# One branch over the skipped wide-path stages, and one merged VectorE product per batch in the counts sweep

## What was changed

It has two parts. First, the four stages ahead of `target_shares`, and the two behind the sums, stand each in one `with wide_stages(nc, k)`: all engines load the flag, and one branch of the whole program goes over all of these stages, their barriers and the clearing of their semaphores included. Inside, the stages no longer ask (`on_path` with None).

Second, the three weight products of a batch become one of 128 x 1200. The one-hots move into one buffer `hot`: its first block holds the unweighted keys of all three buffers, the next three the weighted keys of one buffer each. For that ScalarE writes the weights into `weights` in three rotated orders (one copy each, beside the smaller copy of `tab`), so that part s of buffer s is the first weight part, and TensorE turns seven columns into `pT` instead of five. The three matmuls of a window keep 100, 50 and 50 columns; the first one reads two blocks of `hot` that lie apart.

```diff
+@contextmanager
+def wide_stages(nc, k):
+    spread = nc.values_load(k.wide[0:1, 0:1], min_val=0, max_val=1)
+    with nc.If(spread > 0):
+        with nc.Block() as block:
+            @block.sync
+            def _(sp):
+                sp.nop()
...
+        yield
...
+def merged_hots(dve, k, low_hot, hot, s, tab, weights, of, hot0, seen):
+    n = of.stop - of.start
+    low = tab[:, 0, of].rearrange("p (h c) -> p h c", c=QW).unsqueeze(2)
+    key = tab[:, 1, of].rearrange("p (h c) -> p h c", c=PAIR).unsqueeze(2)
+    shape = [P, n // PAIR, KEYS, PAIR]
+    whole = [P, n // PAIR, PARTS, KEYS, PAIR]
+    dve.tensor_tensor(hot[:, 0, :, s], k.keys.rearrange("p t a c -> p (t a) c").unsqueeze(1).broadcast_to(shape),
+                      key.broadcast_to(shape), ALU.is_equal).then_inc(hot0, 1)
+    dve.tensor_tensor(low_hot[:, :, :, :], k.lows[:, :, :].unsqueeze(1).broadcast_to([P, n // QW, P, QW]),
+                      low.broadcast_to([P, n // QW, P, QW]), ALU.is_equal)
+    dve.wait_ge(hot0, seen)
+    return dve.tensor_tensor(hot[:, 1 + s], hot[:, 0, :, s:s + 1].broadcast_to(whole),
+                             weights[:, of.start // PAIR:of.stop // PAIR].unsqueeze(3).broadcast_to(whole), ALU.mult)
+
+def merged_sums(pe, out, low_hot, hot, s, h, c, start):
+    pe.matmul(out[:, 0:2 * KEYS], low_hot, hot[:, 0:2 + s:1 + s, h, s, :, c], start=start, stop=False,
+              skip_group_check=True)
+    for part in range(1, PARTS):
+        ins = pe.matmul(out[:, KEYS:2 * KEYS], low_hot, hot[:, 1 + s, h, (s + part) % PARTS, :, c], start=False,
+                        stop=part == PARTS - 1, skip_group_check=True)
+    return ins
...
-        tab = m.sb("tab", [P, 2, 2 + PARTS, TW], BF16)
+        tab = m.sb("tab", [P, 2, 2, TW], BF16)
+        weights = m.sb("weights", [P, 2, HOTS, TW // PAIR, PARTS, PAIR], BF16)
-        key_hot = m.sb("key_hot", [P, HOTS, BW // PAIR, 1 + PARTS, KEYS, PAIR], BF16)
+        hot = m.sb("hot", [P, 1 + HOTS, BW // PAIR, PARTS, KEYS, PAIR], BF16)
...
-                        dve.wait_ge(tabs, t + 1)
+                        dve.wait_ge(tabs, 2 * (t + 1))
...
-                    nc.scalar.activation(tab[:, t % 2], pT[:, :, :], ACT.Copy).then_inc(tabs, 1)
+                    nc.scalar.activation(tab[:, t % 2], pT[:, 0:2, :], ACT.Copy).then_inc(tabs, 1)
+                    for s in range(HOTS):
+                        parts = pT[:, 2 + -s % PARTS:2 + -s % PARTS + PARTS, :].rearrange("p f (h c) -> p f h c", c=PAIR)
+                        ins = nc.scalar.activation(weights[:, t % 2, s].rearrange("p h f c -> p f h c"), parts, ACT.Copy)
+                    ins.then_inc(tabs, 1)
...
-                                            *(slab[:, t % 2, :, 3 + f] for f in range(PARTS)))):
+                                            *(slab[:, t % 2, :, 3 + f % PARTS] for f in range(2 * PARTS - 1)))):
...
-        turn_counts(nc, k, f"turn_back{n}", wide_only=True)
-        store_rows(nc, k, g, [(0, g.src_rows)], f"srows{n}", True)
-        gat_max(nc, k, g)
-        turn_counts(nc, k, f"turn{n}", wide_only=True)
+        with wide_stages(nc, k):
+            turn_counts(nc, k, f"turn_back{n}")
+            store_rows(nc, k, g, [(0, g.src_rows)], f"srows{n}", None)
+            gat_max(nc, k, g)
+            turn_counts(nc, k, f"turn{n}")
...
-        store_rows(nc, k, g, [(2, g.dst_rows[0]), (3, g.dst_rows[1])], f"drows{n}", True)
-        gat_sums(nc, k, g, True)
+        with wide_stages(nc, k):
+            store_rows(nc, k, g, [(2, g.dst_rows[0]), (3, g.dst_rows[1])], f"drows{n}", None)
+            gat_sums(nc, k, g, None)
```

More of the change, by code:

```diff
@@ L143, in on_path, with _ @@
     with eng.If(spread > 0 if wide else spread < 1):
+        yield
[7 more added lines that the diff above has]
+                sp.nop()
+            @block.gpsimd
+            def _(pool):
+                pool.nop()
+            @block.vector
+            def _(dve):
+                dve.nop()
+            @block.scalar
+            def _(act):
+                act.nop()
+            @block.tensor
+            def _(pe):
+                pe.nop()
         yield
@@ L382, in sweep_counts @@
         pw = m.ps("pw", [P, QUADS, BANK])
-        pT = m.ps("pT", [P, 2 + PARTS, TW], BF16)
+        pT = m.ps("pT", [P, 1 + 2 * PARTS, TW], BF16)
         pV = m.ps("pV", [P, P])
@@ L388, in sweep_counts @@
         evicted, contracted, v_ready = (m.sem(n) for n in ("evicted", "contracted", "v_ready"))
+        assert HOTS == PARTS
         order = [(t, b) for t in range(TILES) for b in range(batches_of(t))]
@@ L455, in make_hots @@
                     if b == 0:
-                        dve.wait_ge(tabs, t + 1)
+                        dve.wait_ge(tabs, 2 * (t + 1))
                     if n >= HOTS:
                         dve.wait_ge(quads, QB * (n - HOTS + 1))
-                    one_hots(dve, k, low_hot[:, n % HOTS], key_hot[:, n % HOTS], tab[:, t % 2],
-                              slice(b * BW, (b + 1) * BW), hot0, n + 1).then_inc(hots, 1)
+                    merged_hots(dve, k, low_hot[:, n % HOTS], hot, n % HOTS, tab[:, t % 2], weights[:, t % 2, n % HOTS],
+                                slice(b * BW, (b + 1) * BW), hot0, n + 1).then_inc(hots, 1)
                 def finish_tile(t):
@@ L505, in turn @@
                     if t:
-                        pe.wait_ge(tabs, t)
+                        pe.wait_ge(tabs, 2 * t)
                     for f, at in enumerate((slab[:, t % 2, :, 2], key[:, :],
-                                            *(slab[:, t % 2, :, 3 + f] for f in range(PARTS)))):
+                                            *(slab[:, t % 2, :, 3 + f % PARTS] for f in range(2 * PARTS - 1)))):
                         ins = pe.transpose(pT[:, f, :], at, k.identb[0:TW, 0:TW])
@@ L519, in windows @@
                         for c in range(QW):
-                            ins = window_sums(pe, pw[:, u % QUADS, c * 2 * KEYS:(c + 1) * 2 * KEYS],
-                                              low_hot[:, n % HOTS, q, :, c], key_hot[:, n % HOTS, q * (QW // PAIR) + c // PAIR, :, :, c % PAIR], c == 0)
+                            ins = merged_sums(pe, pw[:, u % QUADS, c * 2 * KEYS:(c + 1) * 2 * KEYS],
+                                              low_hot[:, n % HOTS, q, :, c], hot, n % HOTS,
+                                              q * (QW // PAIR) + c // PAIR, c % PAIR, c == 0)
                         ins.then_inc(quads, 1)
@@ L1543, in _ @@
             def _(sp):
-                with on_path(sp, k, True):
+                with on_path(sp, k, None):
                     with sp.Fori(0, heads) as h:
@@ L1551, in _ @@
             def _(act):
-                with on_path(act, k, True):
+                with on_path(act, k, None):
                     act.wait_ge(bias_set, 1)
@@ L1573, in _ @@
             def _(dve):
-                with on_path(dve, k, True):
+                with on_path(dve, k, None):
                     dve.memset(bias[:, :], FAR).then_inc(bias_set, 1)
```

## What the kernel has to compute

```
x = layernorm(x + gin(x, src, dst, edge_weight))
x = layernorm(x + mean_layer(x, [src, dst]))
x = layernorm(x + gat(x, src, dst))          # two attention layers: 8 heads of 16, then 1 head of 128
x = layernorm(x + sage(x, edge_attr, src, dst))   # five mean aggregations
```

## The kernel as it stood

| | us |
|---|---|
| median of 3 runs | 2176.25 (2167.15 to 2178.49) |
| the profiled execution | 2175.78 |
| its span | 2174.00 |
| PE busy | 1647.7 (76%) |
| PEld busy | 1484.0 (68%) |
| DVE busy | 1521.7 (70%) |
| ACT busy | 1223.1 (56%) |
| POOL busy | 881.9 (41%) |

### One profiled run, no edit

How to read it: one execution, slowest core, us unless ns; L and a number is a source line. 1 busy time by engine, 2 the same in 40 slices (tenths; PEclk the granted TensorE clock), 3 DMA queues, 4 the chain that set the end, 5 groups by cost and what they waited for, 6 DMA issues and landing times. The chain is left out here.

```text
span 2174.0 us, 57241 instructions
## 1 busy us (share of the span) xinstructions
PE 1647.7 (76%) x22964; PEld 1484.0 (68%) x22964; DVE 1521.7 (70%) x2713; ACT 1223.1 (56%) x1910; POOL 881.9 (41%) x554
## 2 busy tenths in 40 slices
PE   5599999964588872298887888812897099999996
PEld 1599999953466752187777778712897078988985
DVE  6799999934587763399999999953685734444445
ACT  1355555421355542299888889911675056666665
POOL 0799899602454450288888797100000000000000
PEclk9799999975799995599999999966899589999998
DMA  1100000002111113210111110022100300000001
GB/s 55 40 13 14 11 15 11 13 7 82 47 45 53 48 37 71 51 37 11 41 40 40 40 36 21 22 63 73 67 13 15 105 6 1 3 1 3 16 1 49
DMA packets 84081, 71.66 MB, mean 33 GB/s; under 512 B 21790, under 2 KB 74161, under 8 KB 83713
## 3 DMA queue, kind: packets, MB, share of 16 engines
q1 hardware_dynamic: 80487, 65.31, 10.3%
q0 software_dynamic: 3328, 2.56, 0.6%
HBM read 49.01 MB, written 18.84 MB: 31 GB/s over the span
## 5 line engine op out<-in xcount | busy, mean ns | idle before, releaser
L2172 ACT ACTIVATE branch_mask<-branch_row,att_att 128x3126 bf16<-128x3126 f32 (+1 forms) x208 | 460.8, 2289 | 49.1 <-DMA branch_row<-dst_row 38.0
L2472 PE MATMUL sage_acc<-sage_cr,sage_hl 128*128 128x448 f32 x1750 | 380.1, 372 | 0.0
L438 POOL DMA_INDIRECT swp_slab<-records,e_rows x100 | 321.6, 3216 | 90.8 <-POOLq L119 56.1
L2249 PE MATMUL branch_acc<-branch_v,branch_mask 128*128 128x102 bf16 (+1 forms) x5000 | 297.4, 214 | 63.2 <-DVE branch_mask L2199 40.5
L2472 PEld LDWEIGHTS sage_acc<-sage_cr,sage_hl 128*128 128x128 f32 x1750 | 324.2, 189 | 27.6 <-issue 0.4
L2428 POOL TENSOR_TENSOR sage_xr<-sage_xr,sage_b 128x640 f32<-128x640 f32 x5 | 7.8, 1575 | 787.9 <-DMA sage_xr<-x 787.9
L2205 DVE TENSOR_TENSOR branch_mask<-branch_mask,k_C 128x3126 bf16<-128x3126 bf16 (+1 forms) x208 | 312.5, 1549 | 20.5 <-ACT branch_mask L2172 19.8
L2498 ACT ACTIVATE sage_cr<-k_C 128x896 fp32r<-128x896 bf16 x250 | 235.2, 945 | 159.3 <-PE sage_acc L2472 154.8
L2249 PEld LDWEIGHTS branch_acc<-branch_v,branch_mask 128*128 128x128 bf16 (+1 forms) x5000 | 255.1, 100 | 88.7 <-DVE branch_mask L2199 44.8
L2556 DVE CAST sage_cr<-k_C 128x896 fp32r<-128x896 bf16 x250 | 127.6, 511 | 228.6 <-PE sage_acc L2472 225.2
L362 PE MATMUL swp_pw<-swp_key_hot,swp_low_hot 128*128 128x100 bf16 x1568 | 201.0, 218 | 29.1 <-DVE swp_key_hot L356 28.9
(11 more groups left out here) (297 smaller groups left out, 2894.8 us busy)
## 6 DMA issues: line engine op xcount, KB each, us to landing
branch_row<-dst_row SPq DMA_DIRECT2D x24, 384.0 KB
mean_feat<-in_edge_attr SPq DMA_DIRECT2D x50, 144.0 KB, 2.2
branch_row<-dst_row SPq DMA_DIRECT2D x8, 411.0 KB
table<-lin_tab SPq DMA_DIRECT2D x5, 340.0 KB, 5.5
branch_tab<-table SPq DMA_DIRECT2D x8, 212.5 KB
att_sums<-branch_mask SPq DMA_DIRECT2D x8, 212.5 KB, 2.4
post_sums<-att_sums SPq DMA_DIRECT2D x5, 340.0 KB, 3.3
table<-lin_tab SPq DMA_DIRECT2D x5, 322.5 KB, 2.5
```

What stands on the lines that cost most here:

```text
L438: pool.indirect_dma_start(slab[:, t % 2, j * ROW:(j + 1) * ROW, :].rearrange("p e f -> p (e f)"), None, k.records, bass.IndirectOffsetOnAx ...
L2172: nc.scalar.activation(mask[:, slot(e, s), cols(lo, hi)], row[:, cols(lo, hi)], ACT.Relu, bias=g.att[:, 1, bass.ds(h + s * heads, 1)], sca ...
L2249: ins = pe.matmul(block_of(e, t)[0:wide.stop - wide.start], mask[:, slot(e, s), wide], v[:, s, 0:2, :, :].rearrange("p x r c -> p (x r c)" ...
L2472: ins = pe.matmul(acc[:, bank, 0:hi - lo], hl[:, part, g % RING, :], cr[:, n % CR_SLOTS, lo - first:hi - first], start=False, stop=s == TI ...
```

## A guess before measuring

No single bound: stages behind barriers; the counts sweep's undisturbed tile is a 14.48 us loop through VectorE and TensorE, plus late gathers. 2175.8 - 30 (branch) - 15 (sweep) = 2131 us, range 2112 to 2160.

## Measured

The edit saved 2.5% of the run time.

The changed kernel takes 2119.24 us (median of 3 runs, 2117.33 to 2120.72) against 2176.25 before: a ratio of 0.9748, 95% interval 0.9729 to 0.9767. The forecast was 2131 with a range of 2112 to 2160. The profiled execution took 2119.24 (span 2117.4), 56.5 less than the one of before.

What follows compares the result with a forecast made beforehand.

Steps and rivals of the forecast that it cites:

- The merged product: Counts sweep, VectorE: one product of 1200 elements takes 0.69 us instead of three at 0.83; a batch falls from 1.70 to 1.56.
- The other rate, 1.54: Rival, counts sweep: the merged product runs at the f32 rate, 1.54 us instead of 0.69; 2254 us in all; chance 0.02.
- The unchanged loop: Counts sweep: -0.14 us of VectorE and +0.13 of two more transposes cancel; an undisturbed tile stays at 14.48 us.
- ScalarE's copies: Counts sweep: three more weight copies, at most 1.3 us a tile, hidden; only tile 0 pays openly, 0.9 us.
- The stalls: Middle of the counts sweep: late gathers cost 19.2 us; VectorE's longer idle at the copy gains 14, 5 kept.
- the first and last tiles: Counts sweep where TensorE has no product to do: follow VectorE, some 16 batches x 0.14 = 2.2 us gained.
- The branch: Skipped stages: one jump of 3.7 us gains 9.4 us ahead of each target_shares, 5.9 and 5.5 behind the sums: -30 us.
- gathers that stay late: Rival, counts sweep: gathers come loose only at copy and key, so the sweep gains nothing; 2146 us; chance 0.20.
- starved gathers: Rival, counts sweep: one long product lets gathers through in fewer places, every tile like 18.03 us; 2209 us; chance 0.08.
- the dear jump: Rival, skipped stages: jumps cost 6.1 us on each engine, so only 15 of the 30 us come; 2146 us; chance 0.13.
- the free jump: Rival, skipped stages: no long jump at all, so the branch gains 37 us; 2124 us in all; chance 0.07.

Runs made afterwards that it cites:

- the run with five: Changed kernel with five transposes a tile instead of seven, ScalarE making the rotated weight copies with five instructions instead of three: 2118.39 us, ratio 0.9754.
- the memset: Changed kernel with a 128x1024 fp32 memset on VectorE ahead of the wait for the product's copy, tiles 0 to 19: 2121.22 us, ratio 0.9752.
- the comparison: Changed kernel with VectorE's pause ahead of the product's copy filled by a two-input bf16 comparison of 128x1536, tiles 0 to 19: 2133.54 us, ratio 0.9822.
- three products: Changed kernel, its layout, seven transposes and rotated weights kept, with the weight product split into three instructions again: 2140.28 us, ratio 0.984.
- the run with the short branch: Changed kernel with only the row stores of the skipped stages left behind the two branches, so the jump is short: 2112.52 us, ratio 0.9717.
- before without gathers: Kernel before the change without the indirect gathers of tiles 2 to 24 (wrong counts from tile 2 on): 2154.84 us, ratio 0.9908.

## Review

### Why the prediction was right

**The merged product** was sized right: 0.69 forecast, 0.70 from start to start, a batch 1.57 for 1.56. The other rate, 1.54, did not come.

**The unchanged loop** was right: 14.46 in nearly every tile for 14.48. Both terms are seen singly: +0.12 for the new layout with the product split again, 0.09 of it the transposes by the run with five, and -0.14 in that the full kernel is back at 14.46. ScalarE's copies cost one wait of 1.7 us, in tile 0, for 0.9.

**The stalls** are the term that was too small. The mechanism was the forecast one: a pause that lets the stuck gather end and a further one pass, one more short gather a tile. In numbers that all these kernels share, a blocked gather ends 0.77 to 0.78 behind the start of a break in the two-input instructions, and the next begins 0.30 later. (Four of the kernel before, of 8.4 to 9.5 us, ended as far behind a batch's last product at a place where the rows show no break.) From this I estimate that a pause of more than 1.08 us lets the next one begin inside it. The pause is 1.60 in the kernel after (259.26 to 260.86) and 1.17 with the memset (217.81 to 218.98, where the next batch starts): the next gather took 0.90 and 0.91, and four a tile were through by the key, or 0.8 behind the products ahead of it. It is 0.62 with the comparison and 0.61 with three products: the next took 1.28 and 1.27, and there were three. What stays open is why VectorE's batches between the copy and the key let these gathers pass in 0.9 to 2.2 us, while the one that begins behind the key stands for 10 beside the same instructions. I had kept 5 of the 19.2 us, supposing that VectorE could now wait a little at the key. In the profiled run little of that came, and 18.3 were gained; in the run with the short branch some of it did, so that a part of this miss is a matter of the execution.

The second mis-sized term is that of the first and last tiles, 2.2 less 0.9 for a start-up: they gave 6.0. Most of the difference was a late gather here too, at the third key. Before (a wait of 3.39 us), after, and before without gathers:

```profile
93.19 0.30 DVE L450 TENSOR_SCALAR swp_key<-swp_slab,e_first 64x128 bf16<-64x128 f32 x1 [3.39 <-DMA swp_slab<-records,e_rows]
```
```profile
89.19 0.29 DVE L507 TENSOR_SCALAR swp_key<-swp_slab,e_first 64x128 bf16<-64x128 f32 x1
```
```profile
89.40 0.29 DVE L448 TENSOR_SCALAR swp_key<-swp_slab,e_first 64x128 bf16<-64x128 f32 x1
```

I had read the stalls in the middle stretch alone, where the view begins at 105, and priced the edges by VectorE's work; the longest wait of the earlier trace rows, 3.4, is this one. The sweep gave 24.3 for the 15 forecast.

**The branch** was right: 32.3 for 30.2. TensorE's jump took 3.59 to 4.22 for the assumed 3.7, VectorE reached target_shares 3.1 and 3.8 behind its own branch, whose record is 0.08. SyncE's load came 0.46 behind its branch for 0.45, and the 5.9 and 5.5 were met; ahead of target_shares 10.5 came twice for 9.4.

**The rivals.** The periods rule out gathers that stay late, and starved gathers too, with the opposite sign from what was feared: the kernel with more boundaries between products has the late ones. The branch rows rule out the dear jump and the free jump, though 2124, the free jump's time, lies nearer to the result than the forecast: only the rows tell that the 9 us came from the sweep. That the total stayed inside the range owes something to its width: both terms of the sweep and that of the branch were too small, and the errors added.

The Trainium skill (SBUF — State Buffer, "Who interferes with whom") has a VectorE instruction with two SBUF inputs contend with a GpSimd instruction that reads SBUF. The traces agree in so far as the two-input comparison in the pause kept the gather of 11.01 us waiting and the key, with one tensor to read, did not keep that of 3.95. A lock that ends with each instruction, as the prediction read it, does not hold here; some 10 us of separate comparisons and products acted as one. And the 108 ns that the Trainium skill gives a compare-and-branch (Advanced Engine Details and Errata, "Control Flow Timing") is nearer to TensorE's 0.2 to 0.4 where the target is near than to the 3.6 to 4.2 where it is far.

### What to carry to other kernels

Time taken from an engine that isn't the bound can still count if a third engine lives on its pauses: look at where the freed time collects, and whether it is long enough there to serve whoever is waiting. Sum the stalls of a wait over the whole stage, its first tiles included, before giving back a part for caution; taking the suspect away altogether (gathers left out) prices it in one run. Skipped stages cost barriers and jumps: put one branch around them. What is left, here 10.6 us, is for the larger part the length of the jump: with little code to skip it was 3.9, within the spread of the runs. To place such bodies where the straight path needs no far jump was not tried.

### What was not expected of the hardware

A gather that is blocked takes the same 0.77 to 0.78 us to end once VectorE breaks its run of two-input bf16 instructions, whether it is then idle for 1.4 us (kernel after), for 0.04 (three products), or goes on with a key (kernel before, 75.85 to 76.14). One engine's branch can be recorded with 0.08 us while its next instruction starts 3.1 to 3.8 us later; only TensorE's record shows the delay.
